# Gating pass: the gate over time added by VectorE in f32 instead of by TensorE, ScalarE at both ends of each tile, eight tile slots

## The chip, the cores and the metric

One core of one Trainium2 chip runs the program. The metric is device time in microseconds, the median of three runs.

## The reference

x is 64 x 256 x 56 x 56 f32, read as B = 8 entries of T = 8 frames.

```python
def _gn(v, G=32, eps=1e-5):            # per frame, groups of 8 channels
    ...
    return ((g - m) / jnp.sqrt(s + eps)).reshape(v.shape)

def _branch(x5, w, g, b, axis):
    y = jnp.moveaxis(x5, axis, 1)
    p = jnp.stack([y.max(axis=1), y.mean(axis=1)], axis=1)
    z = lax.conv_general_dilated(p, w, ...)      # 3x3x3, two planes to one
    ...
    z = (z - mu) * lax.rsqrt(var + EPS) * g + b  # mu, var over all of z
    gate = jax.nn.sigmoid(z)
    return x5 * jnp.moveaxis(gate, 1, axis)
...
y1 = _branch(x5, w_str, gamma[0], beta[0], 2)   # gate over channels
y2 = _branch(x5, w_sr, gamma[1], beta[1], 1)    # gate over time
y3 = _branch(x5, w_trh, gamma[2], beta[2], 3)   # gate over rows
y4 = _branch(x5, w_trw, gamma[3], beta[3], 4)   # gate over columns
out = 0.25 * (y1 + y2 + y3 + y4)
...
x = x + _L0_conv_ref(_gn(x), ...)
```

Each gate is constant along its own axis. With m the group mean and r a quarter of the reciprocal deviation, an element of the output is x + (x - m) * r * (g1 + g2 + g3 + g4).

## The kernel before

A first pass over all tiles takes statistics, pools and convolves; the conv results go to memory. The gating pass is a second pass over 128 tiles (8 entries x 2 channel halves x 8 frames), each 128 channels x 3136 positions in f32, in from x and out again. For every tile TensorE sums the four gates in PSUM, in seven chunks of 448 columns: the transposed gates over rows and columns (GT, three bf16 parts) times selector rows that also hold the channel-gate rows (SELR), and the identity times the three bf16 parts of the gate over time (G2P), 42 matmuls in groups of three, three and one chunk on two sets of three banks. ScalarE moves each group out of PSUM as 1 + r * sum into AB; VectorE forms (x - m) * AB and then adds m (row 0 of RM2 holds -m). Four tile slots V are shared by load, compute and store, and SyncE's queue issues all the transfers. Once per channel half, ScalarE computes the gates over time, rows and columns and VectorE splits them into bf16 parts between the tiles.

Of the kernel before, what the change touches and what calls it, by code (L numbers as in the profile page):

```python
# [32 lines left out]
SLOTS = 4  # L33
ROWS = 4
# [74 lines left out]
def build(nc, x, w_str, w_sr, w_trh, w_trw, gamma, beta, k_sq, k_mask, k_mask1, k_kind, k_gate, k_sel, out):  # L109
# [8 lines left out]
    with ctx:  # L118
# [101 lines left out]
        G2F = take2(HW)  # L220
# [4 lines left out]
        AB = take2(2, HW)  # L225
        G2P = take2(2, 3, HW, dt=BF16)
# [4 lines left out]
        R4 = take2(2, T)  # L231

        take4, _ = taker(AB.offset, AB.offset + 2 * HW)
# [75 lines left out]
        y_in = [sem(f"y_in{i}") for i in range(SLOTS)]  # L309
# [3 lines left out]
        a_up = sem("a_up")  # L313
        scaled = sem("scaled")
        done = sem("done")
        y_out = [sem(f"y_out{i}") for i in range(SLOTS)]
# [86 lines left out]

        def split_part(dve, e, g, number):

            if number < 4:
                full, rest, parts = G34F, G34Z, G34P[:, g]
            else:
                full, rest, parts = G2F, G2Z, G2P[:, g]
            if number == 0:  # L410
                dve.wait_ge(g34_up, e + 1)
            elif number == 4:
                dve.wait_ge(g2_up, e + 1)
            else:
                dve.wait_ge(split, 9 * e + number)
            if number % 4 == 0:
                ins = nc.vector.tensor_copy(parts[:, 0, :], full)
            elif number % 4 == 1:
                ins = nc.vector.tensor_tensor(rest, full, parts[:, 0, :], ALU.subtract)  # L419
            elif number % 4 == 2:  # L420
                ins = nc.vector.tensor_copy(parts[:, 1, :], rest)
            else:
                ins = nc.vector.tensor_tensor(parts[:, 2, :], rest, parts[:, 1, :], ALU.subtract)  # L423
            ins.then_inc(split, 1)

        def quarter_r(dve, e, g):

            dve.wait_ge(rm_in, (e + 1) * 16)
            nc.vector.tensor_tensor(R4[:, g, :], RM2[:, g, 2, :], dims(CONST, 1, (0, T)), ALU.mult).then_inc(split, 1)

# [4 lines left out]
        def _(sp):  # L435
# [63 lines left out]
            def step1(b, i, first, last):  # L499
# [9 lines left out]
                if last and i == SECOND + 1:  # L509


                    free_slot(sp, B * STEPS)
                    sp.dma_start(G2F[0:TEAR, :], k_sel).then_inc(sel_in, 16)
# [78 lines left out]
            g1_rows = g1_d.rearrange("s (n c) -> n s c", c=HW)  # L592

            def step2(b, i, first, last):
                n, g, t = at(b, i), i // T, i % T
                if not last and t == 2:
                    if not first:
                        sp.wait_ge(done, n - 10)
                    sp.dma_start(RM2[:, g].rearrange("p a n -> p (a n)"), st_d[b, g]).then_inc(rm_in, 16)
                if lagged(i, 10, first, last):  # L600
                    j = (i - 10) % STEPS
                    e = b if i >= 10 else b - 1
                    sp.wait_ge(done, n - 9)
                    sp.dma_start(ot[e, j // T, j % T], V[:, j % SLOTS, :]).then_inc(y_out[j % SLOTS], 16)
                if first and i == 7:

                    sp.wait_ge(g1_split, 1)
                    for s in range(3):
                        sp.dma_start(g1_d[s].rearrange("(p n) -> p n", p=P), Z1P[:, s, :]).then_inc(g1_out, 16)
                if lagged(i, 7, first, last):  # L610
                    j = (i - 7) % STEPS
                    e = b if i >= 7 else b - 1
                    if first and i == 7:
                        sp.wait_ge(g1_out, 48)
                        sp.wait_ge(sel_up, 1)
                    if not (first and i < 7 + ROWS):
                        sp.wait_ge(gates_mm, (n - 7 - ROWS + 1) * G2)
                    sp.dma_start(SELR[TEAR:TEAR + 3, j % ROWS, :], g1_rows[e * T + j % T]).then_inc(row_in[j % ROWS], 16)
                    if not (first and i < 7 + SLOTS):

                        sp.wait_ge(y_out[j % SLOTS], (e * (STEPS // SLOTS) + j // SLOTS) * 16)
                        sp.dma_start(V[:, j % SLOTS, :], xt[e, j // T, j % T]).then_inc(y_in[j % SLOTS], 16)
                if not last and t == 0:
                    if later(b) or g:
                        sp.wait_ge(split, 9 * (b * HALVES + g))
                        sp.dma_start(G2Z, z2_d[b, P * g:P * (g + 1), :]).then_inc(z2_in, 16)
                    sp.dma_start(G34Z, z34_d[b, P * g:P * (g + 1), :]).then_inc(z34_in, 16)

            run(sp, step2)
            for s in y_out:  # L630
                sp.wait_ge(s, 16 * B * STEPS // SLOTS)
# [65 lines left out]
        def _(act):  # L697
# [125 lines left out]
            act.wait_ge(sel_up, 1)  # L823

            def step2(b, i, first, last):
                g, t = i // T, i % T
                e = b * HALVES + g
                if lagged(i, 9, first, last):
                    j, m = (i - 9) % STEPS, at(b, i - 9)
                    if not (first and i < 11):  # L830
                        act.wait_ge(scaled, m - 1)
                    for gr in range(G2):
                        act.wait_ge(gates_mm, m * G2 + gr + 1)
                        nb = min(3, CHUNKS - 3 * gr)
                        bank = (3 * j + gr) % 2 * 3
                        nc.scalar.activation(  # L836
                            AB[:, j % 2, 3 * CH * gr:3 * CH * gr + nb * CH].rearrange("p (n c) -> p n c", c=CH),
                            PS[:, bank:bank + nb, 0:CH], ACT.Identity, scale=R4[:, j // T, j % T:j % T + 1],
                            bias=ONES[:, 0:1]).then_inc(a_up, 1)
                if not last and t == 2:  # L840
                    if later(b) or g:
                        act.wait_ge(split, 9 * e)
                    act.wait_ge(z2_in, (e + 1) * 16)

                    for r in range(QO):
                        ins = gate(dims(G2F, W * r, (1, QO), (QO * W, DOWN), (QO, ACROSS)),
                                   dims(G2Z, QO * N2 * r, (N2, QO), (ACROSS, DOWN), (1, ACROSS)), 1)
                    ins.then_inc(g2_up, 1)
                    act.wait_ge(z34_in, (e + 1) * 16)
                    for s in range(2):  # L850
                        for r in range(QO):
                            ins = gate(dims(G34F, 2 * r * TEAR + s * W, (1, QO), (TEAR, 2), (QO, ACROSS)),
                                       dims(G34Z, QO * 2 * N34 * r + s * N34, (2 * N34, QO), (ACROSS, 2), (1, ACROSS)), 2 + s)
                    ins.then_inc(g34_up, 1)

# [4 lines left out]
        def _(dve):  # L860
# [70 lines left out]
            def step1(b, i, first, last):  # L931
# [4 lines left out]
                if last and i == SECOND + 2:  # L936

                    dve.wait_ge(sel_in, 16)
                    for a in range(ROWS):
                        link(nc.vector.tensor_copy(SELR[0:TEAR, a, :], G2F[0:TEAR, :]))  # L940
# [116 lines left out]
            for number in range(8):  # L1057
                split_part(dve, 0, 0, number)
            quarter_r(dve, 0, 0)

            def step2(b, i, first, last):
# [7 lines left out]
                if lagged(i, 9, first, last):  # L1069
                    j, m = (i - 9) % STEPS, at(b, i - 9)  # L1070
                    e = b if i >= 9 else b - 1
                    g, t, slot = j // T, j % T, j % SLOTS
                    v, mean = V[:, slot, :], RM2[:, g, 0, t:t + 1]
                    dve.wait_ge(y_in[slot], (e * (STEPS // SLOTS) + j // SLOTS + 1) * 16)
                    dve.wait_ge(rm_in, (e * HALVES + g + 1) * 16)
                    dve.wait_ge(a_up, (m + 1) * G2)
                    nc.vector.scalar_tensor_tensor(out=v, in0=v, scalar=mean, in1=AB[:, j % 2, :], op0=ALU.add,  # L1077
                                                   op1=ALU.mult).then_inc(scaled, 1)
                    dve.wait_ge(scaled, m + 1)
                    nc.vector.tensor_scalar(v, v, mean, None, ALU.subtract).then_inc(done, 1)  # L1080
                n, ge, te = at(b, i), i // T, i % T
                if not last and te >= 3 and (later(b) or ge):
                    if te == 3 and (later(b)):
                        dve.wait_ge(gates_mm, (n - 11) * G2)
                        dve.wait_ge(a_up, (n - 11) * G2)
                    for number in {3: (0, 1, 2, 3), 4: (4,), 5: (5,), 6: (6,), 7: (7,)}[te]:
                        split_part(dve, b * HALVES + ge, ge, number)
                    if te == 7:
                        quarter_r(dve, b * HALVES + ge, ge)
# [5 lines left out]
        def _(pe):  # L1095
# [108 lines left out]
            def step2(b, i, first, last):  # L1204
                if lagged(i, 8, first, last):
# [3 lines left out]
                    pe.wait_ge(split, 9 * (e * HALVES + g) + 4)  # L1209
# [7 lines left out]
                if lagged(i, 9, first, last):  # L1217
# [3 lines left out]
                    if j % T == 0:  # L1221
                        pe.wait_ge(split, 9 * (e * HALVES + g + 1))
                    pe.wait_ge(gt_up, m + 1)
                    pe.wait_ge(row_in[j % ROWS], (e * (STEPS // ROWS) + j // ROWS + 1) * 16)
                    for gr in range(G2):
                        if not (first and i == 9 and gr < 2):
                            pe.wait_ge(a_up, m * G2 + gr - 1)
                        for ch in range(3 * gr, min(CHUNKS, 3 * gr + 3)):
                            dst = PS[:, (3 * j + gr) % 2 * 3 + ch - 3 * gr, 0:CH]
                            cols = slice(ch * CH, (ch + 1) * CH)  # L1230
                            for s in range(3):

                                k = TEAR + 3 if s == 0 else TEAR
                                nc.tensor.matmul(dst, GT[0:k, j % 2, s, :], SELR[0:k, j % ROWS, cols], start=(s == 0),  # L1234
                                                 stop=False)
                            for s in range(3):
                                ins = nc.tensor.matmul(dst, IDB, G2P[:, g, s, cols], start=False, stop=(s == 2))  # L1237
# [65 lines left out]
```

## Time and profile before

| what | value |
|---|---|
| time, median of 3 | 3576.03 us (3575.99 to 3584.78) |
| profiled execution | 3571.03 us, span 3569.2 us |
| busy: TensorE, VectorE, ScalarE, whole span | 88%, 84%, 60% |
| 2700 to 2900 us (gating pass): TensorE, VectorE, ScalarE busy | 176.78, 143.95, 100.32 us |
| the same: TensorE's granted clock, DMA share, GB/s | 0.96, 0.92, 359 |
| ScalarE, 128x3136 f32 to f32 (L789, first pass), mean | 2990 ns |
| VectorE, copy of transposed gates out of PSUM (L1067), mean | 351 ns |
| ScalarE, sigmoids (L818), 2700 to 3500 us | 66.0 + 31.6 us |
| TensorE, waits before the transposes (L1214), same stretch | 37.2 us |

"Busy" is time in which the engine executes; the granted clock is a share of TensorE's full speed; the DMA share is the mean busy share of the core's 16 DMA engines. The gating pass fills the span from about 2300 us on.

### The profile page before, as it was taken

To read this page: it belongs to the slowest core of one execution; us is meant where nothing else is said; L and a number is where in the kernel's file an instruction comes from. 1 tells how busy PE (TensorE), PEld (TensorE's weight loads), DVE (VectorE), ACT (ScalarE), POOL (GpSimd) and SP (SyncE) were. 2 spreads that over 40 slices of the span, in tenths; PEclk is the share of its full clock that TensorE was granted. 3 is DMA by queue.
4 is the path that set the end of the run, shared out by engine and by line. 5 is a ranking of instruction groups with operands and counts; after the bars stand their busy time and mean duration, and the time that the engine had idled before them with its cause. 6 is when DMAs were issued, how large, how long until landed. Compare 5 with 4: busy or idle time off the path is not lost.

```text
span 3569.2 us, 51890 instructions
## 1 busy us (share of the span) xinstructions
PE 3150.6 (88%) x15076; PEld 1995.3 (56%) x15076; DVE 2999.7 (84%) x2610; ACT 2152.7 (60%) x6413; POOL 1465.5 (41%) x1271
## 2 busy tenths in 40 slices
PE   6788998999999998999999995488898988888888
PEld 4556766766766766766766752344444444444444
DVE  6999998998999998998998992377777777777776
ACT  4676776776776777767777760245444444544443
POOL 2697676776766766766766761000000000000000
PEclk8889999999999999999999997799999999999999
DMA  3266667666767667667767746479899999999998
GB/s 125 91 221 214 194 220 219 197 218 219 211 213 218 214 200 220 220 189 224 230 173 230 235 139 204 149 280 369 350 351 360 355 355 361 366 354 350 359 356 326
DMA packets 234135, 899.31 MB, mean 252 GB/s; under 512 B 80407, under 2 KB 144711, under 8 KB 178375
## 3 DMA queue, kind: packets, MB, share of 16 engines
q1 hardware_dynamic: 233847, 896.16, 72.9%
q8 instruction: 96, 1.57, 0.2%
q14 instruction: 192, 1.57, 0.1%
HBM read 575.64 MB, written 320.43 MB: 251 GB/s over the span
## 4 chain that ended last, share of the span: by engine, by line
POOL 29%; issue 23%; PE 18%; DVE 13%; ACT 7%; DMA 2%; SPq 1%; POOLq 1%; DVEq 0%; ACTq 0%
POOL S L660 9%; PE PS L1234 8%; PE PS L1237 8%; POOL S L673 6%; POOL S L669 5%; DVE S L1077 4%; ACT S L818 4%; ACT S L836 3%; POOL S L666 3%; POOL S L688 3%; POOL S L683 2%; DVE S L419 2%; DVE S L423 2%; PE PS L1126 1%; DVE S L1006 1%
## 5 line engine op out<-in xcount | busy, mean ns | idle before, releaser
L836 ACT ACTIVATE S<-PS,S 128x1344 f32<-128x1344 f32 (+1 forms) x384 | 455.6, 1221 | 664.3 <-PE PS L1237 660.8
L1126 PE MATMUL PS<-S 120*128 120x392 f32 (+3 forms) x2304 | 758.8, 482 | 90.3 <-DMA S<-p_d 90.3
L1151 PE MATMUL PS<-S 128*128 128x224 f32 x3584 | 753.2, 370 | 64.9 <-DMA S<-x 48.7
L1151 PEld LDWEIGHTS PS<-S 128*128 128x128 f32 x3584 | 709.4, 201 | 87.8 <-issue 48.9
L1234 PE MATMUL PS<-S 112*128 112x448 bf16 (+1 forms) x2688 | 678.3, 361 | 83.1 <-ACT S L836 82.3
L1077 DVE SCALAR_TENSOR_TENSOR S<-S 128x3136 f32<-128x3136 f32 x128 | 445.7, 3482 | 325.8 <-ACT S L836 325.8
L660 POOL TENSOR_TENSOR S<-S 128x2240 f32<-128x2240 f32 x96 | 476.4, 4963 | 498.4 <-DVE S L969 496.6
L1237 PE MATMUL PS<-S 128*128 128x448 bf16 x2688 | 671.5, 358 | 0.0
L1126 PEld LDWEIGHTS PS<-S 120*128 120x128 f32 x2304 | 440.4, 197 | 324.2 <-issue 319.3
L748 ACT ACTIVATE S<-S 128x56 bf16<-128x56 f32 x2048 | 484.6, 244 | 5.6 <-issue 5.6
L1234 PEld LDWEIGHTS PS<-S 112*128 112x128 bf16 (+1 forms) x2688 | 256.4, 99 | 332.6 <-ACT S L836 93.4
L978 DVE TENSOR_REDUCE S<-S 128x28 f32<-128x1568 f32 x256 | 442.2, 1767 | 0.0
L1006 DVE TRANSPOSE_TENSOR_REDUCE S<-S 128x98 f32<-128x3136 f32 x128 | 439.1, 3431 | 0.0
L1237 PEld LDWEIGHTS PS<-S 128*128 128x128 bf16 x2688 | 264.0, 98 | 263.4 <-issue 20.8
L748 ACT ACTIVATION_READ_ACCUMULATOR S<-S 128x1 f32 x2048 | 399.2, 196 | 0.0
L789 ACT ACTIVATE S<-S 128x3136 f32<-128x3136 f32 x128 | 382.7, 2990 | 0.0
L776 ACT ACTIVATE S<-S 128x3136 bf16<-128x3136 f32 x128 | 370.9, 2898 | 0.1
L960 DVE TENSOR_TENSOR S<-S 128x3136 f32<-128x3136 f32 x96 | 329.6, 3433 | 10.0 <-ACT S L803 10.0
L956 DVE TENSOR_TENSOR S<-S 128x1568 f32<-128x1568 f32 x128 | 231.7, 1810 | 74.4 <-ACT S L789 59.9
L673 POOL TENSOR_TENSOR S<-S 128x392 f32<-128x392 f32 (+2 forms) x384 | 268.7, 700 | 30.1
L1080 DVE TENSOR_SCALAR S<-S 128x3136 f32<-128x3136 f32 x128 | 237.2, 1853 | 4.6
L669 POOL TENSOR_TENSOR S<-S 128x784 f32<-128x784 f32 x128 | 238.0, 1859 | 0.0
(111 smaller groups left out, 3153.6 us busy)
## 6 DMA issues: line engine op xcount, KB each, us to landing
S<-x SPq DMA_DIRECT2D x256, 1568.0 KB, 9.1
out<-S SPq DMA_DIRECT2D x128, 1568.0 KB, 6.3
S<-p_d SPq DMA_DIRECT2D x768, 122.5 KB
p_d<-S SPq DMA_DIRECT2D x16, 3360.0 KB, 11.0
S<-p_d SPq DMA_DIRECT2D x192, 140.0 KB
z_d<-S SPq DMA_DIRECT2D x128, 196.0 KB, 9.1
S<-z_d SPq DMA_DIRECT2D x16, 1568.0 KB, 11.1
p_d<-S SPq DMA_DIRECT2D x16, 1344.0 KB, 14.1
```

What stands on the lines that cost most here:

```text
L660: nc.gpsimd.tensor_tensor(TACC[:, 1, TROWS * W:HW], TACC[:, 1, TROWS * W:HW], v[:, TROWS * W:HW], ALU.add).then_inc(t_summed, 1)
L669: nc.gpsimd.tensor_tensor(WT, rows[:, :, 0:W // 2], rows[:, :, W // 2:W], ALU.add).then_inc(w_tree, 1)
L673: nc.gpsimd.tensor_tensor(WT[:, :, 0:left], WT[:, :, 0:left], WT[:, :, left:2 * left], ALU.add).then_inc(w_tree, 1)
L748: ins = nc.scalar.activation(JUNK2[:, h, :], V[:, j2 % SLOTS, h * W:(h + 1) * W], ACT.Copy, accum_out=sums[:, column(h):column(h) + 1])
L836: nc.scalar.activation(AB[:, j % 2, 3 * CH * gr:3 * CH * gr + nb * CH].rearrange("p (n c) -> p n c", c=CH), PS[:, bank:bank + nb, 0:CH], A ...
L978: nc.vector.tensor_reduce(half_of(pooled(g, 0, t, 1), e), dims(v, 2 * e * W, (QO * W, DOWN), (W, 2), (1, W)), AX.X, ALU.max)
L1006: nc.vector.tensor_reduce(cx, v.rearrange("p (k i) -> p k i", i=SQ32), AX.X, ALU.max, apply_transpose=True).then_inc(maxed, 1)
L1077: nc.vector.scalar_tensor_tensor(out=v, in0=v, scalar=mean, in1=AB[:, j % 2, :], op0=ALU.add, op1=ALU.mult).then_inc(scaled, 1)
L1126: last = nc.tensor.matmul(dst, band_[:, tap, :], src, start=(number == 0), stop=(number == TAPS - 1), skip_group_check=True)
L1151: ins = nc.tensor.matmul(PS[:, HSUM, 0:HB], IDN, V[:, i % SLOTS, ch * HB:(ch + 1) * HB], start=(ch == 0), stop=(ch == HW // HB - 1))
L1234: nc.tensor.matmul(dst, GT[0:k, j % 2, s, :], SELR[0:k, j % ROWS, cols], start=(s == 0), stop=False)
L1237: ins = nc.tensor.matmul(dst, IDB, G2P[:, g, s, cols], start=False, stop=(s == 2))
```

## The change

VectorE adds the gate over time, kept in f32, while it takes the sum of the other three out of PSUM; the identity matmuls, the bf16 parts of that gate and their splits go. ScalarE first scales x in place, to (x - m) * r, VectorE then forms (AB + 1/r) * that, and ScalarE adds m last. The tile slots go from 4 to 8 in this pass, each load is issued four steps ahead of ScalarE's first operation on its tile, and the channel-gate rows are fetched from ScalarE's queue instead of SyncE's.

```diff
+SLOTS2 = 8
...
-        AB = take2(2, HW)
-        G2P = take2(2, 3, HW, dt=BF16)
+        AB = take2(HW)
+        Z1W = take2(HW)
+        G2F = [G2A, Z1W]
         G34Z = take2(T * 2 * W)
...
+        IR4 = take2(2, T)
+        NM4 = take2(2, T)
+        PM = take2(2, T)
+        VX = take2(SLOTS2 - SLOTS, HW)
...
+        PARTS = 8
+
+        def slot2(j):
+
+            k = j % SLOTS2
+            return V[:, k, :] if k < SLOTS else VX[:, k - SLOTS, :]
+
+        def loads2(e, j):
+
+            return (e * (STEPS // SLOTS2) + j // SLOTS2 + 1) * 16
+
         def split_part(dve, e, g, number):
 
-            if number < 4:
-                full, rest, parts = G34F, G34Z, G34P[:, g]
-            else:
-                full, rest, parts = G2F, G2Z, G2P[:, g]
+            full, rest, parts = G34F, G34Z, G34P[:, g]
             if number == 0:
                 dve.wait_ge(g34_up, e + 1)
-            elif number == 4:
-                dve.wait_ge(g2_up, e + 1)
             else:
-                dve.wait_ge(split, 9 * e + number)
-            if number % 4 == 0:
+                dve.wait_ge(split, PARTS * e + number)
+            if number == 0:
                 ins = nc.vector.tensor_copy(parts[:, 0, :], full)
-            elif number % 4 == 1:
+            elif number == 1:
                 ins = nc.vector.tensor_tensor(rest, full, parts[:, 0, :], ALU.subtract)
-            elif number % 4 == 2:
+            elif number == 2:
                 ins = nc.vector.tensor_copy(parts[:, 1, :], rest)
             else:
                 ins = nc.vector.tensor_tensor(parts[:, 2, :], rest, parts[:, 1, :], ALU.subtract)
             ins.then_inc(split, 1)
 
-        def quarter_r(dve, e, g):
+        def scales(dve, e, g):
 
             dve.wait_ge(rm_in, (e + 1) * 16)
             nc.vector.tensor_tensor(R4[:, g, :], RM2[:, g, 2, :], dims(CONST, 1, (0, T)), ALU.mult).then_inc(split, 1)
+            nc.vector.tensor_scalar(PM[:, g, :], RM2[:, g, 0, :], -1.0, None, ALU.mult).then_inc(split, 1)
+            dve.wait_ge(split, PARTS * e + 5)
+            nc.vector.reciprocal(IR4[:, g, :], R4[:, g, :]).then_inc(split, 1)
+            nc.vector.tensor_tensor(NM4[:, g, :], R4[:, g, :], RM2[:, g, 0, :], ALU.mult).then_inc(split, 1)
 
         block = ctx.enter_context(nc.Block())
 
@@ -510,7 +527,7 @@
 
 
                     free_slot(sp, B * STEPS)
-                    sp.dma_start(G2F[0:TEAR, :], k_sel).then_inc(sel_in, 16)
+                    sp.dma_start(G2A[0:TEAR, :], k_sel).then_inc(sel_in, 16)
                 if last and SECOND + 2 <= i < SECOND + 2 + SLOTS:
                     k = i - SECOND - 2
                     sp.dma_start(V[:, k, :], xt[0, 0, k]).then_inc(y_in[k], 16)
@@ -589,7 +606,6 @@
             sp.wait_ge(p1_out, B * 16)
             sp.wait_ge(s1_out, B * 16 * CHUNKS)
             sp.dma_start(Z1F, z1_d.rearrange("b t h w -> (b t h w)").rearrange("(p n) -> p n", p=P)).then_inc(z1_in, 16)
-            g1_rows = g1_d.rearrange("s (n c) -> n s c", c=HW)
 
             def step2(b, i, first, last):
                 n, g, t = at(b, i), i // T, i % T
@@ -601,34 +617,29 @@
                     j = (i - 10) % STEPS
                     e = b if i >= 10 else b - 1
                     sp.wait_ge(done, n - 9)
-                    sp.dma_start(ot[e, j // T, j % T], V[:, j % SLOTS, :]).then_inc(y_out[j % SLOTS], 16)
-                if first and i == 7:
+                    sp.dma_start(ot[e, j // T, j % T], slot2(j)).then_inc(y_out[j % SLOTS2], 16)
+                if first and i == 4:
 
                     sp.wait_ge(g1_split, 1)
                     for s in range(3):
                         sp.dma_start(g1_d[s].rearrange("(p n) -> p n", p=P), Z1P[:, s, :]).then_inc(g1_out, 16)
-                if lagged(i, 7, first, last):
-                    j = (i - 7) % STEPS
-                    e = b if i >= 7 else b - 1
-                    if first and i == 7:
-                        sp.wait_ge(g1_out, 48)
-                        sp.wait_ge(sel_up, 1)
-                    if not (first and i < 7 + ROWS):
-                        sp.wait_ge(gates_mm, (n - 7 - ROWS + 1) * G2)
-                    sp.dma_start(SELR[TEAR:TEAR + 3, j % ROWS, :], g1_rows[e * T + j % T]).then_inc(row_in[j % ROWS], 16)
-                    if not (first and i < 7 + SLOTS):
-
-                        sp.wait_ge(y_out[j % SLOTS], (e * (STEPS // SLOTS) + j // SLOTS) * 16)
-                        sp.dma_start(V[:, j % SLOTS, :], xt[e, j // T, j % T]).then_inc(y_in[j % SLOTS], 16)
+                    for j in range(SLOTS, SLOTS2):
+                        sp.dma_start(slot2(j), xt[0, j // T, j % T]).then_inc(y_in[j], 16)
+                if lagged(i, 4, first, last) and not (first and i < 4 + SLOTS2):
+                    j = (i - 4) % STEPS
+                    e = b if i >= 4 else b - 1
+                    sp.wait_ge(y_out[j % SLOTS2], (e * (STEPS // SLOTS2) + j // SLOTS2) * 16)
+                    sp.dma_start(slot2(j), xt[e, j // T, j % T]).then_inc(y_in[j % SLOTS2], 16)
                 if not last and t == 0:
                     if later(b) or g:
-                        sp.wait_ge(split, 9 * (b * HALVES + g))
+                        sp.wait_ge(split, PARTS * (b * HALVES + g))
+                        sp.wait_ge(g2_up, b * HALVES + g)
                         sp.dma_start(G2Z, z2_d[b, P * g:P * (g + 1), :]).then_inc(z2_in, 16)
                     sp.dma_start(G34Z, z34_d[b, P * g:P * (g + 1), :]).then_inc(z34_in, 16)
...
-                if lagged(i, 9, first, last):
-                    j, m = (i - 9) % STEPS, at(b, i - 9)
-                    if not (first and i < 11):
-                        act.wait_ge(scaled, m - 1)
-                    for gr in range(G2):
-                        act.wait_ge(gates_mm, m * G2 + gr + 1)
-                        nb = min(3, CHUNKS - 3 * gr)
-                        bank = (3 * j + gr) % 2 * 3
-                        nc.scalar.activation(
-                            AB[:, j % 2, 3 * CH * gr:3 * CH * gr + nb * CH].rearrange("p (n c) -> p n c", c=CH),
-                            PS[:, bank:bank + nb, 0:CH], ACT.Identity, scale=R4[:, j // T, j % T:j % T + 1],
-                            bias=ONES[:, 0:1]).then_inc(a_up, 1)
+                if lagged(i, 6, first, last):
+                    j = (i - 6) % STEPS
+                    e6 = b if i >= 6 else b - 1
+                    if first and i == 6:
+                        act.wait_ge(g1_out, 48)
+                    if not (first and i < 6 + ROWS):
+                        act.wait_ge(gates_mm, (at(b, i) - 6 - ROWS + 1) * G2)
+                    nc.scalar.dma_start(SELR[TEAR:TEAR + 3, j % ROWS, :], g1_rows[e6 * T + j % T]).then_inc(row_in[j % ROWS], 16)
+                if lagged(i, 8, first, last):
+                    j = (i - 8) % STEPS
+                    e8 = b if i >= 8 else b - 1
+                    g8, t8, v = j // T, j % T, slot2(j)
+                    act.wait_ge(y_in[j % SLOTS2], loads2(e8, j))
+                    act.wait_ge(split, PARTS * (e8 * HALVES + g8 + 1))
+                    nc.scalar.activation(v, v, ACT.Identity, scale=R4[:, g8, t8:t8 + 1],
+                                         bias=NM4[:, g8, t8:t8 + 1]).then_inc(xm_up, 1)
                 if not last and t == 2:
+                    act.wait_ge(z34_in, (e + 1) * 16)
                     if later(b) or g:
-                        act.wait_ge(split, 9 * e)
-                    act.wait_ge(z2_in, (e + 1) * 16)
-
-                    for r in range(QO):
-                        ins = gate(dims(G2F, W * r, (1, QO), (QO * W, DOWN), (QO, ACROSS)),
-                                   dims(G2Z, QO * N2 * r, (N2, QO), (ACROSS, DOWN), (1, ACROSS)), 1)
-                    ins.then_inc(g2_up, 1)
-                    act.wait_ge(z34_in, (e + 1) * 16)
+                        act.wait_ge(split, PARTS * e)
                     for s in range(2):
                         for r in range(QO):
                             ins = gate(dims(G34F, 2 * r * TEAR + s * W, (1, QO), (TEAR, 2), (QO, ACROSS)),
                                        dims(G34Z, QO * 2 * N34 * r + s * N34, (2 * N34, QO), (ACROSS, 2), (1, ACROSS)), 2 + s)
                     ins.then_inc(g34_up, 1)
+                if not last and t in (3, 4):
+                    if t == 3:
+                        act.wait_ge(z2_in, (e + 1) * 16)
+                        if later(b):
+                            act.wait_ge(a_up, (at(b, i) - 11) * G2)
+                    for r in (0, 1) if t == 3 else (2, 3):
+                        ins = gate(dims(G2F[g], W * r, (1, QO), (QO * W, DOWN), (QO, ACROSS)),
+                                   dims(G2Z, QO * N2 * r, (N2, QO), (ACROSS, DOWN), (1, ACROSS)), 1)
+                    if t == 4:
+                        ins.then_inc(g2_up, 1)
+                if lagged(i, 9, first, last):
+                    j, m = (i - 9) % STEPS, at(b, i - 9)
+                    g9, t9, v = j // T, j % T, slot2(j)
+                    act.wait_ge(scaled, m + 1)
+                    nc.scalar.activation(v, v, ACT.Identity, scale=1.0, bias=PM[:, g9, t9:t9 + 1]).then_inc(done, 1)
...
                 if lagged(i, 9, first, last):
                     j, m = (i - 9) % STEPS, at(b, i - 9)
                     e = b if i >= 9 else b - 1
-                    g, t, slot = j // T, j % T, j % SLOTS
-                    v, mean = V[:, slot, :], RM2[:, g, 0, t:t + 1]
-                    dve.wait_ge(y_in[slot], (e * (STEPS // SLOTS) + j // SLOTS + 1) * 16)
-                    dve.wait_ge(rm_in, (e * HALVES + g + 1) * 16)
+                    g, t, v = j // T, j % T, slot2(j)
+                    if t == 0:
+                        dve.wait_ge(g2_up, e * HALVES + g + 1)
+                    if not (first and i < 10):
+                        dve.wait_ge(scaled, m)
+                    for gr in range(G2):
+                        dve.wait_ge(gates_mm, m * G2 + gr + 1)
+                        nb = min(3, CHUNKS - 3 * gr)
+                        bank = (3 * j + gr) % 2 * 3
+                        cols = slice(3 * CH * gr, 3 * CH * gr + nb * CH)
+                        nc.vector.tensor_tensor(AB[:, cols].rearrange("p (n c) -> p n c", c=CH),
+                                                PS[:, bank:bank + nb, 0:CH],
+                                                G2F[g][:, cols].rearrange("p (n c) -> p n c", c=CH), ALU.add).then_inc(a_up, 1)
+                    dve.wait_ge(xm_up, m + 1)
                     dve.wait_ge(a_up, (m + 1) * G2)
-                    nc.vector.scalar_tensor_tensor(out=v, in0=v, scalar=mean, in1=AB[:, j % 2, :], op0=ALU.add,
+                    nc.vector.scalar_tensor_tensor(out=v, in0=AB, scalar=IR4[:, g, t:t + 1], in1=v, op0=ALU.add,
                                                    op1=ALU.mult).then_inc(scaled, 1)
-                    dve.wait_ge(scaled, m + 1)
-                    nc.vector.tensor_scalar(v, v, mean, None, ALU.subtract).then_inc(done, 1)
-                n, ge, te = at(b, i), i // T, i % T
+                ge, te = i // T, i % T
                 if not last and te >= 3 and (later(b) or ge):
-                    if te == 3 and (later(b)):
-                        dve.wait_ge(gates_mm, (n - 11) * G2)
-                        dve.wait_ge(a_up, (n - 11) * G2)
-                    for number in {3: (0, 1, 2, 3), 4: (4,), 5: (5,), 6: (6,), 7: (7,)}[te]:
+                    for number in {3: (0,), 4: (1,), 5: (2,), 6: (3,), 7: ()}[te]:
                         split_part(dve, b * HALVES + ge, ge, number)
                     if te == 7:
-                        quarter_r(dve, b * HALVES + ge, ge)
+                        scales(dve, b * HALVES + ge, ge)
 
             run(dve, step2)
 
@@ -1206,7 +1236,7 @@
                     j, m = (i - 8) % STEPS, at(b, i - 8)
                     e = b if i >= 8 else b - 1
                     g, t = j // T, j % T
-                    pe.wait_ge(split, 9 * (e * HALVES + g) + 4)
...
-                    if j % T == 0:
-                        pe.wait_ge(split, 9 * (e * HALVES + g + 1))
                     pe.wait_ge(gt_up, m + 1)
                     pe.wait_ge(row_in[j % ROWS], (e * (STEPS // ROWS) + j // ROWS + 1) * 16)
                     for gr in range(G2):
@@ -1231,10 +1259,8 @@
                             for s in range(3):
 
                                 k = TEAR + 3 if s == 0 else TEAR
-                                nc.tensor.matmul(dst, GT[0:k, j % 2, s, :], SELR[0:k, j % ROWS, cols], start=(s == 0),
-                                                 stop=False)
-                            for s in range(3):
-                                ins = nc.tensor.matmul(dst, IDB, G2P[:, g, s, cols], start=False, stop=(s == 2))
+                                ins = nc.tensor.matmul(dst, GT[0:k, j % 2, s, :], SELR[0:k, j % ROWS, cols],
+                                                       start=(s == 0), stop=(s == 2))
```

## Rows read from the trace of the kernel before

**Rows 1.** Groups of instructions, 2700 to 3500 us: busy us, mean ns | idle before.

```profile
L1237 PE MATMUL PS<-S 128*128 128x448 bf16 x1722 | 430.1, 358 | 0.0
...
L1077 DVE SCALAR_TENSOR_TENSOR S<-S 128x3136 f32<-128x3136 f32 x83 | 289.0, 3482 | 202.8 <-ACT S L836 202.8
...
L1234 PE MATMUL PS<-S 115*128 115x448 bf16 x574 | 208.4, 363 | 54.0 <-ACT S L836 53.4
...
L423 DVE TENSOR_TENSOR S<-S 128x3136 bf16<-128x3136 f32 x11 | 37.6, 3418 | 0.0
```

**Rows 2.** Waits of SyncE's DMA queue, 2700 to 3500 us: us, times, longest.

```profile
SPq L604 <- DVE S L1080: 615.6, 82, 12.3
```

**Rows 3.** DMA, 2700 to 3500 us: GB/s in 40 slices; the queue's MB, share.

```profile
GB/s 359 422 271 377 366 400 284 362 374 376 323 356 385 342 353 353 384 346 349 343 405 335 352 352 403 325 354 359 401 322 347 361 403 295 373 349 417 287 365 351
...
q1 hardware_dynamic: 28423, 285.58, 91.9%
```

More of the change, by code:

```diff
@@ L219, in build @@
         G2Z = take2(HW)
-        G2F = take2(HW)
+        G2A = take2(HW)
         GT = take2(2, 3, P, dt=BF16)
@@ L231, in build @@
         R4 = take2(2, T)
-        take4, _ = taker(AB.offset, AB.offset + 2 * HW)
+        IR4 = take2(2, T)
+        NM4 = take2(2, T)
+        PM = take2(2, T)
+        VX = take2(SLOTS2 - SLOTS, HW)
+        take4, _ = taker(AB.offset, AB.offset + 2 * HW + 16)
         Z1F = take4(ZC)
@@ L308, in build @@
         row_in = [sem(f"row_in{i}") for i in range(ROWS)]
-        y_in = [sem(f"y_in{i}") for i in range(SLOTS)]
+        y_in = [sem(f"y_in{i}") for i in range(SLOTS2)]
         gt_mm = sem("gt_mm")
@@ L313, in build @@
         a_up = sem("a_up")
+        xm_up = sem("xm_up")
         scaled = sem("scaled")
         done = sem("done")
-        y_out = [sem(f"y_out{i}") for i in range(SLOTS)]
+        y_out = [sem(f"y_out{i}") for i in range(SLOTS2)]
         CONSTS = 16 * 12
@@ L630, in _ @@
             for s in y_out:
-                sp.wait_ge(s, 16 * B * STEPS // SLOTS)
+                sp.wait_ge(s, 16 * B * STEPS // SLOTS2)
         @block.gpsimd
@@ L823, in _ @@
             act.wait_ge(sel_up, 1)
+            g1_rows = g1_d.rearrange("s (n c) -> n s c", c=HW)
             def step2(b, i, first, last):
@@ L939, in step1 @@
                     for a in range(ROWS):
-                        link(nc.vector.tensor_copy(SELR[0:TEAR, a, :], G2F[0:TEAR, :]))
+                        link(nc.vector.tensor_copy(SELR[0:TEAR, a, :], G2A[0:TEAR, :]))
                     link(nc.vector.memset(GT[96:P, :, 0, :], 1.0))
@@ L1056, in _ @@
             dve.wait_ge(pool_init, 2)
-            for number in range(8):
+            for number in range(4):
                 split_part(dve, 0, 0, number)
-            quarter_r(dve, 0, 0)
+            scales(dve, 0, 0)
             def step2(b, i, first, last):
@@ L1208, in step2 @@
                     g, t = j // T, j % T
-                    pe.wait_ge(split, 9 * (e * HALVES + g) + 4)
+                    pe.wait_ge(split, PARTS * (e * HALVES + g) + 4)
                     if not (first and i == 8):
```

## Prediction

> The change acts in the gating pass alone, the last 1,270 us or so of the span: 128 tiles, one per 9.76 us (800 us over 82 tiles in the stretch that the rows cover).
>
> There TensorE sets the pace: it is busy for 177 of 200 us, and most of what is left is waits for ScalarE to empty PSUM (54 us before L1234 [rows 1]) and for the splits on VectorE's in-order queue (37 us in all before the transposes). The store of a finished tile waits 615 of 800 us for VectorE [rows 2], so the transfers follow the compute. Yet they are close behind: the 16 DMA engines are 91.9% busy [rows 3].
>
> The change removes 21 of 42 large matmuls per tile, so TensorE falls to about half of 8.7 us. VectorE becomes the busiest engine: three adds out of PSUM, estimated from the 3418 ns of a 3136-column f32 operation [rows 1] at 3.6 us with their fixed parts, 3.48 us for the fused operation, 0.35 us for the copy of the transposed gates, 0.43 us for the remaining splits: about 8.0 us with gaps. ScalarE has twice 2.99 us and 1.2 us of sigmoids, 7.2 us. The bytes stay at 285.6 MB over 82 tiles, 3.48 MB per tile. At full share, 357 / 0.92 = 388 GB/s, that is 9.0 us; at the 405 GB/s of its better slices 8.6 us [rows 3]. Eight slots leave loads and stores enough depth for that rate, so the transfers bind and not VectorE.
>
> Sum: 128 x (9.76 - 8.95) = 104 us, and about 5 us at the start, where four of the eight first splits go: 3576 - 109 = 3467 us.
>
> Strongest way to the other side: VectorE reads f32 from PSUM at half its rate, so that the adds take about 7 us and the tile 11.4 us, which gives about 3785 us. A fall of TensorE's granted clock to half would put it at about 8.7 us per tile, still under the transfers.
>
> I expect 3467 us, range 3415 to 3535 us; chances: faster by over 0.3% 0.92, within 0.3% 0.03, slower by over 0.3% 0.05.

## The result and the profile after

The kernel takes 3431.59 us in the median of four runs (3424.66 to 3443.47) against 3579.2 us before, a ratio of 0.9589 with a 95% interval of 0.9558 to 0.9621. That is 148 us less; 109 us were forecast, and the time lies inside the stated range.

The pace of the gating pass is read from the starts of VectorE's fused operation, one per tile. Before, the 128 starts run from 2325.7 to 3558.2 us, 9.70 us per tile; after, from 2322.2 to 3420.5 us, 8.65 us per tile. 127 x 1.057 = 134 us, and with the 3.5 us earlier start this is the difference of 136.6 us between the two spans, up to 1 us. The medians are 11 us further apart than the two traces (3571.0 and 3434.5 us), whose executions lie 8 us under the one and 3 us over the other. In the steady part, 2550 to 3300 us, the pace is 9.81 us before and 8.86 us after.

Busy time by stretch, before (first fence) and after (second); the columns are those of the first line.

```profile
core 0: us, PE busy (x) PEld busy (x) DVE busy (x) ACT busy (x) POOL busy (x), PEclk, DMA share, GB/s
2550.00:3300.00 750.00, 664.14 (x3451) 333.88 (x3452) 553.42 (x315) 364.15 (x349) 0.00 (x0) 0.96 0.92 358
```

```profile
2320.00:2550.00 230.00, 157.47 (x681) 72.08 (x680) 216.54 (x168) 189.34 (x101) 0.00 (x0) 0.85 0.96 396
2550.00:3300.00 750.00, 466.77 (x2033) 213.34 (x2032) 649.56 (x510) 586.56 (x293) 0.00 (x0) 0.84 0.98 393
```

TensorE falls from 89% to 62% busy at a lower granted clock, VectorE rises from 74% to 87%, and the transfers go from 358 to 393 GB/s.

The groups of instructions after, 2550 to 3350 us, in answer to [rows 1] (busy us, mean ns | idle before, releaser):

```profile
L1262 PE MATMUL PS<-S 112*128 112x448 bf16 x1257 | 406.9, 410 | 0.0
L1112 DVE SCALAR_TENSOR_TENSOR S<-S 128x3136 f32<-128x3136 f32 x90 | 313.6, 3485 | 37.5 <-ACT S L854 35.6
L1107 DVE TENSOR_TENSOR S<-PS,S 128x1344 f32<-128x1344 f32 x179 | 269.9, 1548 | 1.0 <-PE PS L1262 0.9
L854 ACT ACTIVATE S<-S 128x3136 f32<-128x3136 f32 x90 | 269.3, 2992 | 0.0
L879 ACT ACTIVATE S<-S 128x3136 f32<-128x3136 f32 x91 | 263.6, 2897 | 44.1 <-DVE S L1112 44.1
L1262 PE MATMUL PS<-S 115*128 115x448 bf16 x628 | 261.6, 417 | 301.5 <-DVE S L1107 301.5
...
L829 ACT ACTIVATE S<-S 128x112 f32<-128x112 f32 x88 | 35.0, 569 | 132.7 <-DMA S<-z_d 132.7
...
L1107 DVE TENSOR_TENSOR S<-PS,S 128x448 f32<-128x448 f32 x89 | 54.8, 616 | 0.0
```

TensorE now waits for VectorE (301 us) and no longer the other way round (0.9 us). The new wait is ScalarE's at L829: 132.7 us in 11 stops for the conv results that the row and column gates are made of.

SyncE's queue after (us in total, times, longest), in answer to [rows 2], and the DMA view of the same stretch, in answer to [rows 3]:

```profile
SPq L620 <- ACT S L879: 466.0, 81, 14.4
SPq L632 <- DMA out<-S: 211.1, 49, 6.6
```

```profile
q1 hardware_dynamic: 30622, 311.36, 97.0%
...
out<-S SPq DMA_DIRECT2D x90, 1568.0 KB, 18.4
S<-x SPq DMA_DIRECT2D x90, 1568.0 KB, 19.9
S<-z_d SPq DMA_DIRECT2D x11, 1568.0 KB, 22.4
S<-z_d SPq DMA_DIRECT2D x11, 448.0 KB, 23.0
```

The DMA engines are 97.0% busy instead of 91.9%, and a load takes 19.9 us from issue to landing where it took 9.2 us: the eight slots keep a backlog. The load before, of the same stretch as [rows 3]:

```profile
S<-x SPq DMA_DIRECT2D x82, 1568.0 KB, 9.2
```

The backlog has a price, seen on the queues' timeline (start us, us, engine line op):

```profile
2718.79 0.36 SPq L638 DMA_DIRECT2D S<-z_d  x1
...
2727.41 0.35 SPq L620 DMA_DIRECT2D out<-S  x1
2733.16 0.33 SPq L632 DMA_DIRECT2D S<-x  x1
2747.54 0.36 SPq L620 DMA_DIRECT2D out<-S  x1
```

```profile
2727.29 2.99 ACT L854 ACTIVATE S<-S 128x3136 f32<-128x3136 f32 x1
2741.64 0.58 ACT L829 ACTIVATE S<-S 128x112 f32<-128x112 f32 x1 [11.36 <-DMA S<-z_d]
2742.02 1.31 ACT L829 ACTIVATE S<-S 128x112 f32<-128x112 f32 x3
```

The load of the small gates' conv results goes out at 2718.8 us behind the backlog, the last of it the 1568 KB load of the gate over time, ScalarE is there for it at about 2730.3 us and starts at 2741.6 us. For 20 us no store is issued.

### The profile page after: what moved, and what is told of

Its sections match the earlier page's. It is cut to its first block, busy times and chain, and to the rows that moved or that the text cites. A ratio compares the mean times of both kernels' runs of the same rounds, so it can differ in the third digit from the quotient of the medians.

```text
span 3432.6 us, 46703 instructions
## 1 busy us (share of the span) xinstructions
PE 2755.7 (80%) x12388; PEld 1763.7 (51%) x12388; DVE 3050.4 (89%) x2850; ACT 2434.4 (71%) x6285; POOL 1455.1 (42%) x1271
## 4 chain that ended last, share of the span: by engine, by line
POOL 29%; issue 23%; DMA 17%; ACT 9%; DVE 7%; PE 4%; SPq 1%; POOLq 1%; ACTq 0%; DVEq 0%
POOL S L671 10%; DMA S<-z_d 9%; DMA out<-S 6%; POOL S L684 6%; POOL S L680 5%; ACT S L854 3%; POOL S L677 3%; ACT S L829 3%; POOL S L699 2%; ACT S L879 2%; POOL S L694 2%; DVE S L1107 2%; PE PS L1262 2%; PE PS L1156 2%; DMA S<-p_d 1%
## 5 line engine op out<-in xcount | busy, mean ns | idle before, releaser
L1262 PE MATMUL PS<-S 112*128 112x448 bf16 (+1 forms) x2688 | 686.7, 413 | 400.9 <-DVE S L1107 395.4
L1262 PEld LDWEIGHTS PS<-S 112*128 112x128 bf16 (+1 forms) x2688 | 276.7, 111 | 759.5 <-DVE S L1107 451.6
L1107 DVE TENSOR_TENSOR S<-PS,S 128x1344 f32<-128x1344 f32 (+1 forms) x384 | 454.8, 1237 | 12.9 <-PE PS L1262 12.8
L879 ACT ACTIVATE S<-S 128x3136 f32<-128x3136 f32 x128 | 370.9, 2897 | 86.1 <-DVE S L1112 86.1
L854 ACT ACTIVATE S<-S 128x3136 f32<-128x3136 f32 x128 | 382.8, 2992 | 2.4 <-issue 2.4
L800 ACT ACTIVATE S<-S 128x3136 f32<-128x3136 f32 x128 | 382.8, 2990 | 0.0
L829 ACT ACTIVATE S<-S 128x112 f32<-128x112 f32 (+2 forms) x193 | 161.4, 988 | 155.1 <-DMA S<-z_d 155.1
```

The lines of the kernel that those rows point to most:

```text
L854: nc.scalar.activation(v, v, ACT.Identity, scale=R4[:, g8, t8:t8 + 1], bias=NM4[:, g8, t8:t8 + 1]).then_inc(xm_up, 1)
L879: nc.scalar.activation(v, v, ACT.Identity, scale=1.0, bias=PM[:, g9, t9:t9 + 1]).then_inc(done, 1)
L1107: nc.vector.tensor_tensor(AB[:, cols].rearrange("p (n c) -> p n c", c=CH), PS[:, bank:bank + nb, 0:CH], G2F[g][:, cols].rearrange("p (n c) ...
L1262: ins = nc.tensor.matmul(dst, GT[0:k, j % 2, s, :], SELR[0:k, j % ROWS, cols], start=(s == 0), stop=(s == 2))
```

## First four experiments: what held the kernel before, and what holds it after

The main theory was that TensorE's work set the pace of before. The rivals: the new division between VectorE and ScalarE, or the slots, gave the gain; and for after, that ScalarE's stop and not the transfers sets the pace.

**Four slots in the changed kernel.**

```diff
-SLOTS2 = 8
+SLOTS2 = 4
...
-                if lagged(i, 4, first, last) and not (first and i < 4 + SLOTS2):
+                if lagged(i, 7, first, last) and not (first and i < 7 + SLOTS2):
```

> The changed kernel with four tile slots instead of eight; the loads go back to seven steps behind the first step of a tile, everything else as changed. Theory A (the eight slots are needed once the compute is shorter, because load, ScalarE's scale, VectorE, ScalarE's last add and the store all hold one slot: about 9.2 + 3.0 + 8 + 2.9 + 6.3 = 29.4 us unloaded, 7.4 us per tile for four slots, and more when transfers overlap): the pace goes back from 8.6 us towards 9.3 to 9.8 us per tile, 3520 to 3580 us. Rival (the gain comes from the shorter compute alone, slots don't matter): 3425 to 3450 us.

It takes 3544.53 us, 0.9899 (0.9868 to 0.9929) of before: 113 us of the 148 are gone, as theory A had it. Its waits, 2550 to 3300 us:

```profile
ACT S L854 <- DMA S<-x: 211.3, 67, 8.8
DVE S L1112 <- ACT S L854: 157.6, 74, 7.4
```

ScalarE waits for the loads and VectorE for ScalarE; the DMA share is 0.93 and the pace 9.70 us. In the new order ScalarE's scale and its last add hold a tile's slot as well, so it needs more slots.

**Each matmul issued twice in the changed kernel.**

```diff
-                            for s in range(3):
+                            for s in range(6):
+                                s = s % 3
```

> The changed kernel with each of the 21 matmuls of a tile issued twice into the same place, so that TensorE has the 42 of before, and nothing else changed. If TensorE's work set the pace of before (main theory), most of the gain goes: the pace is 9.3 to 9.9 us per tile and the time 3520 to 3590 us. If the gain came from ScalarE and VectorE sharing the tile anew and from the slots (rival), it stays at 3430 to 3460 us.

It takes 3447.6 us, 0.9621 (0.9591 to 0.9652) of before. The main theory's 3520 to 3590 us missed; only 16 us of the gain go. In the traces most of that lies ahead of the gating pass, whose first fused operation starts at 2338.3 us instead of 2322.2 us; over the 128 tiles the pace is 8.69 us against 8.65 us. The same stretch, and TensorE's waits in it:

```profile
2550.00:3300.00 750.00, 720.80 (x3888) 372.43 (x3887) 668.97 (x521) 601.05 (x305) 0.00 (x0) 1.00 1.00 402
```

```profile
PE PS L1263 <- DVE S L1107: 29.2, 86, 0.3
```

Its SyncE queue:

```profile
SPq L620 <- ACT S L879: 621.3, 86, 7.9
```

And TensorE's waits before, in the same stretch:

```profile
PE PS L1234 <- ACT S L836: 52.5, 48, 4.3
...
PE PS L1214 <- DVE S L1067: 34.3, 26, 1.5
```

At 42 matmuls in both, TensorE's busy time and waits add up to the pace. Before, 750 us are 76.5 tiles: 664.1 / 76.5 = 8.68 us busy and 86.8 / 76.5 = 1.13 us of waits, 9.81 us. Here they are 86.4 tiles: 8.34 us busy and 0.34 us of waits, 8.68 us. So 0.79 us per tile were waits, and 0.34 us the granted clock, 0.96 before and 1.00 here. The work of 42 matmuls alone asks for no more than 8.34 us. Here TensorE itself sets the pace (81% of the chain of work that ends last), and no load waits for a store to land. In this stretch the pace, 8.68 us, is even shorter than the changed kernel's 8.86 us: the small conv-result loads land after 15.7 us instead of 23.0 us, and ScalarE has no stop for them.

**Conv results loaded a step earlier in the changed kernel,** those of the row and column gates ahead of the large load and no longer behind it.

```diff
-                if not last and t == 0:
-                    if later(b) or g:
-                        sp.wait_ge(split, PARTS * (b * HALVES + g))
-                        sp.wait_ge(g2_up, b * HALVES + g)
-                        sp.dma_start(G2Z, z2_d[b, P * g:P * (g + 1), :]).then_inc(z2_in, 16)
-                    sp.dma_start(G34Z, z34_d[b, P * g:P * (g + 1), :]).then_inc(z34_in, 16)
+                if not last and t == 7 and (g == 0 or more):
+                    nb, ng = b + g, 1 - g
+                    sp.wait_ge(split, PARTS * (b * HALVES + g) + 4)
+                    sp.dma_start(G34Z, z34_d[nb, P * ng:P * (ng + 1), :]).then_inc(z34_in, 16)
+                    sp.wait_ge(g2_up, b * HALVES + g + 1)
+                    sp.dma_start(G2Z, z2_d[nb, P * ng:P * (ng + 1), :]).then_inc(z2_in, 16)
```

> The changed kernel with the conv results of the next channel half loaded one step earlier, those of the row and column gates ahead of the large one, so that ScalarE doesn't stop some 11.5 us in each half for them. If this stop sets the pace of after (theory): one half of eight tiles, 71 us, loses 4 to 8 us, the time is 3330 to 3380 us, and the GB/s stay over 410. If the transfers' rate itself binds (the prediction's step): the stop only moves, 3420 to 3445 us.

It takes 3399.47 us (0.9486 of before, 0.9454 to 0.9519), 32 us less than the changed kernel, between the two forecasts. Its waits and its stretch, 2550 to 3300 us:

```profile
ACT S L866 <- DMA S<-x: 84.8, 44, 2.4
ACT S L841 <- DMA S<-z_d: 60.7, 11, 5.6
```

```profile
SPq L632 <- DMA out<-S: 632.6, 87, 11.0
```

```profile
2550.00:3300.00 750.00, 486.34 (x2102) 222.45 (x2101) 670.38 (x525) 604.59 (x307) 0.00 (x0) 0.84 1.01 408
```

The stop for the conv results shrinks from up to 13.2 us to 5.6 us at most. The pace comes to 8.57 us, and there the transfers bind outright: SyncE's queue waits 633 of 750 us for stores to land, stores in flight make up 93% of the chain of work that ends last, and the DMA share is 1.01. The stop had cost 8.86 - 8.57 = 0.29 us per tile. The run changes the step and the order of the two loads together, so what each is worth isn't separated.

**The kernel before with its 21 identity matmuls left out**, so without the gate over time in the output; four slots and the rest as before.

```diff
-                            for s in range(3):
-                                ins = nc.tensor.matmul(dst, IDB, G2P[:, g, s, cols], start=False, stop=(s == 2))
```

> The kernel before with its 21 identity matmuls left out, so the gate over time is left out of the output; its gates and its splits are still computed, and four slots, ScalarE's move out of PSUM and both of VectorE's operations are as before. If TensorE's work alone held the pace of before: 3430 to 3480 us. If four slots or the VectorE and ScalarE chain hold it as well, so that the rest of the change was needed: 3500 to 3570 us.

It takes 3443.43 us, 0.9611 (0.958 to 0.9642) of before, in the first forecast's range.

```profile
2550.00:3300.00 750.00, 467.81 (x2039) 212.92 (x2037) 616.68 (x352) 403.37 (x387) 0.00 (x0) 0.80 1.00 397
```

Four slots and the old division of the work are enough for 397 GB/s and 8.81 us per tile, once TensorE has half the matmuls. What sets the pace in this run wasn't isolated: SyncE's queue waits 456 us for VectorE and 110 us for stores to land.

## Last two experiments: the waits of before, and the limit of after

**The kernel before with the splits of the gate over time cut to 8 columns** from the second entry on, so that all 42 matmuls stay and the output has the first entry's gate over time in every entry.

```diff
                 full, rest, parts = G2F, G2Z, G2P[:, g]
+                if not (isinstance(e, int) and e < 2):
+                    full, rest, parts = G2F[:, 0:8], G2Z[:, 0:8], G2P[:, g, :, 0:8]
```

> The kernel before with the four splits of the gate over time cut to 8 of 3136 columns from the second entry on (10.4 us of VectorE per eight tiles go; all 42 matmuls of a tile stay, on the parts of the first entry, so the gate over time is that of the first entry). Theory: TensorE sets the pace of before with 8.68 us busy and 1.13 us of waits per tile, and both the waits and the lower clock come from VectorE's and ScalarE's in-order work around it, so without the splits the pace goes from 9.8 towards the 8.7 us per tile of the run with 42 matmuls in the new arrangement: 3440 to 3500 us. Rival: the waits come from the way out of PSUM through ScalarE and AB, and the splits lie in its slack: 3550 to 3580 us.

It takes 3543.61 us, 0.9904 (0.9874 to 0.9934) of before, between the two forecasts: the splits held a quarter of the gain, 36 us. TensorE's remaining waits, 2550 to 3300 us:

```profile
PE PS L1236 <- ACT S L838: 45.5, 62, 3.5
PE PS L1236 <- DMA S<-g_d: 12.8, 9, 1.9
...
PE PS L1216 <- DVE S L1069: 8.5, 7, 1.7
```

The wait at the transposes nearly goes, from 34.3 to 8.5 us; the wait for ScalarE to empty PSUM stays, 45.5 us, and the clock is 0.97.

**The changed kernel storing half of each tile's columns**, the other half of the output left out.

```diff
-                    sp.dma_start(ot[e, j // T, j % T], slot2(j)).then_inc(y_out[j % SLOTS2], 16)
+                    sp.dma_start(ot[e, j // T, j % T][:, 0:HW // 2], slot2(j)[:, 0:HW // 2]).then_inc(y_out[j % SLOTS2], 16)
```

> The changed kernel with each store writing only the first half of the columns, so the other half of the output is left out and a tile moves 2.68 MB instead of 3.48 MB. If the transfers bind the kernel after (the prediction): the pace goes from 8.6 us per tile to what VectorE allows, about 8.0 us, 3340 to 3365 us. If VectorE and ScalarE bind already, so that the transfers only follow: 3415 to 3440 us.

It takes 3322.15 us (0.9275 of before, 0.9254 to 0.9295), 109 us less than the changed kernel and a little under the forecast for transfers that bind.

```profile
2550.00:3300.00 750.00, 527.77 (x2329) 241.14 (x2328) 740.53 (x580) 662.07 (x328) 0.00 (x0) 0.86 0.89 341
```

VectorE is busy for 740.5 of 750 us at 7.74 us per tile: that is the compute's own limit. The backlog is gone (a load lands after 8.4 us), and with it ScalarE's wait for the conv results.

## Why the prediction was right, and where it was not

**The main cause.** Before the change TensorE set the pace of the gating pass, 9.81 us per tile: 8.68 us busy and 1.13 us of waits, most of them for ScalarE to empty PSUM and for VectorE behind its splits. The change takes TensorE off the path, and the pass then runs close to the rate of its transfers, 8.86 us per tile in the steady part (2550 to 3300 us) and 8.65 us over all 128 tiles. Over all tiles the pace before was 9.70 us, and 127 x (9.70 - 8.65) = 134 us of the 137 us between the two traces. That the transfers, with the stop that their backlog causes, are the limit after is shown by storing only half of each tile: 3322.2 us instead of 3431.6 us, with VectorE 99% busy.

**"TensorE sets the pace because of its 42 matmuls, and halving them frees it."** Half right. With the 21 identity matmuls left out and nothing else changed, the old kernel took 3443.4 us, so the halving alone is enough. But with every matmul issued twice, so 42 per tile again, the changed kernel took 3447.6 us: TensorE then needs 8.68 us per tile, against 9.81 us before, as its waits fall from 1.13 to 0.34 us and its granted clock goes from 0.96 to 1.00. The old kernel was held by TensorE's work together with the waits around it, and either remedy reaches nearly the same end. The two gains, 135 and 131 us, can't add up, as little is left behind either: the transfers alone bind at 8.57 us per tile, measured by issuing the conv-result loads earlier. With the matmuls doubled it is TensorE that sets the pace, and no load waits for a store to land; with the identity matmuls left out of the old kernel what binds wasn't isolated.

**"TensorE falls to about half of 8.7 us."** It is busy for 466.8 us in the 84.6 tiles of the steady part, 5.5 us per tile. A matmul of 448 columns has a mean of 410 ns where it had 360 ns, and the granted clock is 0.84 after pauses that add up to 283 us in 750. It costs nothing: VectorE waits 0.9 us for TensorE.

**"VectorE about 8.0 us per tile."** 7.74 us, where it alone binds, with only half of each tile stored. The adds out of PSUM take 2 x 1548 + 616 = 3712 ns against the 3.6 us that were estimated, and the fused operation 3.49 us. The means of all its operations sum to 8.06 us per tile and its busy time to 7.64 us, so successive records overlap, where the estimate had put gaps. The strongest way to a slower kernel, VectorE at half its rate out of PSUM, didn't occur: the trace has 1.15 ns per column out of PSUM and 1.11 ns for the fused operation in SBUF. The Trainium skill, page "VectorE: DVE Perf Modes", section "Why PSUM operands drop a tier", has f32 at the plain rate when an operand lies in PSUM. The trace agrees.

**"The transfers bind, at 8.6 to 9.0 us per tile; 8.95 us was taken."** The steady part has 8.86 us. It isn't the transfers alone: ScalarE stops for up to 13.2 us per eight tiles for conv results that are queued behind the deeper backlog, a term the prediction didn't have. With those loads issued a step earlier and in swapped order the kernel took 3399.5 us, at 8.57 us per tile, 408 GB/s and full DMA share. Two errors met in the figure: 388 GB/s was too low as a limit, and the stop was left out. They pull in opposite directions, so that 8.95 us came near 8.86 us is partly luck.

**The step that was mis-sized** is one pace for all 128 tiles. The first 27 intervals of the changed kernel's pass take 8.11 us each (2322.2 to 2541.2 us). At the 395 GB/s moved there that is 3.20 MB per tile and not 3.48 MB, as the first tiles were loaded ahead of the stretch. So the mean over the pass is 8.65 us and not 8.95 us, worth 127 x 0.30 = 38 us. Against it stand 127 x 0.055 = 7 us, as the pace before was 9.705 us over all tiles and not 9.76 us. The forecast of 109 us becomes 109 + 38 - 7 = 140 us, against 137 us between the traces and 148 us between the medians. The start, 3.5 us earlier where 5 us had been expected, can't be read: in three traces whose code is the same up to the gating pass (the kernel before, with its identity matmuls left out, with its splits cut) the pass's first fused operation starts between 2325.7 and 2342.0 us.

**"Eight slots leave enough depth."** They do, and they are needed: with four slots the changed kernel took 3544.5 us, since ScalarE's scale ahead and its add behind hold a tile's slot for longer. The old order of the operations reaches 397 GB/s with four slots, once its identity matmuls are left out. The eight slots aren't free: the backlog they keep causes ScalarE's stop.

**What stays open.** Of the old kernel's waits, those behind the splits of the gate over time were worth 36 us: with the splits cut to 8 columns it took 3543.6 us. The share of ScalarE's way out of PSUM, of the slots and of the clock in the rest wasn't taken apart. Nor was the effect of the first tiles, with eight slots against four: with four slots, too, the changed kernel's first 25 intervals took 9.17 us and its steady part 9.70 us.

## What to carry to other kernels

An engine's pace is its busy time plus the waits that its neighbours' in-order work puts in front of it; test by doubling its work in the new arrangement before crediting a gain to less work. When a relieved engine has the transfers close behind it (92% busy here), work out the pace of the transfers and of the next engine first, as they cap every remedy. More slots also deepen the queue: a small load that the next stage needs soon must be issued earlier, here a step and ahead of the large load it had stood behind, which together was worth 32 us.

## What the runs showed of the hardware

The DMA engines' busy share doesn't tell how much rate is left. Two stretches of 10 us in the changed kernel, both with full share:

```profile
2840.00:2850.00 10.00, 8.12 (x28) 3.36 (x26) 9.96 (x7) 10.00 (x4) 0.00 (x0) 0.67 1.01 356
...
2870.00:2880.00 10.00, 7.27 (x41) 3.56 (x38) 9.96 (x6) 2.04 (x1) 0.00 (x0) 1.00 1.02 428
```

They moved 356 and 428 GB/s. What tells them apart, such as the mix of loads and stores, wasn't tried. Scaling 357 GB/s at share 0.92 to 388 GB/s at full share was therefore too low a limit; means of 397 to 408 GB/s were held over 750 us. With the matmuls doubled the share was 1.00 as well, although no load waited for a store to land and TensorE set the pace. The Trainium skill, page "DMA: Bandwidth & Descriptors", section "Where 436 GB/s comes from", puts the ceiling of the ports into SBUF at 435.2 GB/s. The trace agrees: the best 10 us of the changed kernel's gating pass, 2580 to 2590 us, moved 434 GB/s. The same section says that for transfers between HBM and SBUF the HBM side, about 358 GB/s, binds. The measurement differs and decides: the changed kernel with its conv results loaded earlier held 408 GB/s over 750 us.

TensorE's granted clock fell with its pauses: 1.00, its level of 2.4 GHz, over 750 us in which its waits of up to 0.3 us summed to 29 us; 0.96 with waits of up to 4.3 us that summed to 87 us; and 0.84 with waits that summed to 283 us, which lies between 1.2 and 2.4 GHz as a mean. The sum of the waits alone doesn't set it: the changed kernel with four slots also had 283 us of them, and 0.78.
